# Filler products of TensorE ahead of the query and key weights' product and the first modulation, in a transformer block on eight cores

### What does this kernel compute?

```python
mod = (_silu(c) @ wmod).reshape(8, 6, 1, -1)
sa, ca, ga, sb, cb, gb = (mod[:, n] for n in range(6))
...
h = _layernorm(x) * (1 + ca) + sa
q, k, v = h @ Wq.T + bq, h @ Wk.T + bk, h @ Wv.T + bv
x = x + ga * (softmax(where(causal, -inf, q @ k.T) / sqrt(128)) @ v)
h = _layernorm(x) * (1 + cb) + sb
y = square(relu(h @ W_fc.T)) @ W_proj.T
# five steps: mem = 0.9 * mem + y - (mem > 1);  count += (mem > 1)
return x + gb * count / 5
```

### Which lines change?

Four small fillers more ahead of `q_weight`, six large ones fewer ahead of `modulation_a`, and the two single large ones around the first pair's transposes are gone. Nothing that is computed changes.

```diff
--- before.py
+++ after.py
@@ -474,13 +474,11 @@
                                   start=j == 0, stop=j == NF - 1)
                 last.then_inc(step_done, 1)
 
-            warm_up(15)
+            warm_up(19)
             q_weight()
-            keep_busy(8)
+            keep_busy(2)
             modulation_a()
-            keep_busy(1)
             t1(0)
-            keep_busy(1)
             gate_a_rows()
             q_bias_column()
             bias_rows()
```

### What did one profiled run look like?

How to read it: one execution, slowest core, us unless ns; L and a number is a source line. 1 busy time by engine, 2 the same in 40 slices (tenths; PEclk the granted TensorE clock), 3 DMA queues, 4 the chain that set the end, 5 groups by cost and what they waited for, 6 DMA issues and landing times.

```text
span 51.5 us, 1141 instructions; the slowest of 8 cores (50.0 to 51.5 us)
## 1 busy us (share of the span) xinstructions
PE 46.0 (89%) x347; PEld 42.1 (82%) x347; DVE 39.5 (77%) x157; ACT 30.4 (59%) x73; POOL 25.4 (49%) x50
## 2 busy tenths in 40 slices
PE   4999999799999999999999999999999999996000
PEld 3665379599998998899999989999999999995000
DVE  0045709999999999699997993977999089899930
ACT  0394807696968999979257677483357925800000
POOL 5807180973899000270084969530534892965100
PEclk9999999999999999999999999999999999999998
DMA  0696896000000000000000000000000000006131
GB/s 0 141 267 158 214 272 223 0 0 0 0 13 6 0 0 6 0 0 0 0 0 0 0 13 0 0 0 0 0 0 0 0 6 13 0 1 201 43 111 51
DMA packets 2598, 2.24 MB, mean 44 GB/s; under 512 B 288, under 2 KB 2336, under 8 KB 2592
## 3 DMA queue, kind: packets, MB, share of 16 engines
q1 hardware_dynamic: 1728, 1.57, 11.4%
q10 hardware_dynamic: 864, 0.59, 3.9%
HBM read 1.64 MB, written 0.52 MB: 42 GB/s over the span
## 4 chain that ended last, share of the span: by engine, by line
PE 83%; DVE 8%; ACT 4%; issue 1%
PE psum L440 16%; PE psum L473 10%; PE psum L265 9%; PE psum L267 9%; PE psum L266 9%; PE psum L429 8%; DVE spikes L910 7%; PE psum L319 7%; PE psum L323 6%; PE psum L404 3%; PE psum L448 2%; PE psum L387 2%; ACT z L609 1%; DVE y_out L917 1%; PE psum L329 1%; ACT key_h L614 1%
## 5 line engine op out<-in xcount | busy, mean ns | idle before, releaser
L910 DVE SCALAR_TENSOR_TENSOR spikes<-psum,spikes 128x128 f32<-128x128 f32 x40 | 8.9, 282 | 1.6 <-PE psum L473 1.3
L440 PE MATMUL psum<-values,probs_t 128*128 128x128 f32 x72 | 9.3, 276 | 0.0
L440 PEld LDWEIGHTS psum<-values,probs_t 128*128 128x128 f32 x72 | 8.6, 192 | 0.2 <-issue 0.2
L473 PE MATMUL psum<-wproj_sb,act 128*128 128x128 f32 x64 | 7.6, 275 | 0.0
L473 PEld LDWEIGHTS psum<-wproj_sb,act 128*128 128x128 f32 x64 | 7.4, 192 | 0.0
L662 ACT ACTIVATE relu<-psum 128x512 f32<-128x512 f32 x8 | 4.6, 597 | 3.5 <-PE psum L267 3.2
L633 ACT ACTIVATE probs<-logits,neg_max 128x128 f32<-128x128 f32 (+7 forms) x8 | 6.2, 770 | 0.8 <-DVE neg_max L848 0.8
L848 DVE CUSTOM_DVE_ANT_0 logits<-psum,mask 128x128 f32<-128x128 f32 (+7 forms) x8 | 5.7, 737 | 0.0
L265 PE MATMUL psum<-h_h,wfc_h 128*128 128x256 f32 x16 | 4.9, 303 | 0.0
L429 PE MATMUL psum<-ident,probs 128*128 128x128 f32 x36 | 4.7, 272 | 0.0
L267 PE MATMUL psum<-h_h,wfc_l 128*128 128x256 f32 x16 | 4.5, 282 | 0.0
(11 more groups left out here) (119 smaller groups left out, 111.3 us busy)
## 6 DMA issues: line engine op xcount, KB each, us to landing
x_in<-x SPq DMA_DIRECT2D x4, 128.0 KB, 4.0
out<-y_out SPq DMA_DIRECT2D x5, 64.0 KB, 1.8
wfc_sb<-w_fc_t SPq DMA_DIRECT2D x1, 256.0 KB, 5.7
wproj_sb<-w_proj_t SPq DMA_DIRECT2D x1, 256.0 KB, 5.8
mod_b_sb<-w_mod_b SPq DMA_DIRECT2D x1, 192.0 KB, 5.1
out<-y_out ACTq DMA_DIRECT2D x3, 64.0 KB, 1.7
qk_sb<-w_qk ACTq DMA_DIRECT2D x1, 129.5 KB, 2.8
mod_a_sb<-w_mod_a ACTq DMA_DIRECT2D x1, 128.0 KB, 3.5
```

The source lines that it names most:

```text
L440: last = mm(dst[:, 0:D], probs_t[t][:, k, :], values[:, k, :], start=k == 0, stop=k == t)
L473: last = mm(dst[:, i * P:(i + 1) * P], act2[c][:, j, own], wproj_sb[:, j, :], start=j == 0, stop=j == NF - 1)
L910: v.scalar_tensor_tensor(spikes[:, own, :], src, thetas[n], spikes[:, own, :], ALU.is_gt, ALU.add)\
```

### How long did it take before?

| | |
|---|---|
| time, median of 3 runs | 53.27 us (53.2 to 55.46) |
| the profiled execution's own time | 53.32 us |
| its span on the slowest core (core 3) | 51.5 us |
| spans of the 8 cores | 50.0 to 51.5 us |
| busy share of that span: PE, PEld, DVE, ACT, POOL | 89%, 82%, 77%, 59%, 49% |
| share of the chain that ended last: PE, DVE, ACT | 83%, 8%, 4% |
| fillers of 256 columns (L319) in that chain | 9% of the span |
| fillers of 512 columns (L323) in that chain | 6% of the span |

### What was expected?

TensorE was taken to set the end, by when the second token pair's transposes can start; an earlier scale column gains about 0.3 us, so 53.3 - 0.3 = 53.0 us, range 52.5 to 54.2 us.

### What happened to the run time?

Run time went up by 3.7%.

| | before | after |
|---|---|---|
| time, median of 6 runs each | 53.67 us (53.2 to 55.46) | 55.66 us (55.09 to 55.73) |
| ratio after to before | | 1.037, 95% interval 1.030 to 1.044 |
| profiled execution's span, slowest core | 51.5 us | 53.5 us |
| spans of the 8 cores | 50.0 to 51.5 us | 50.4 to 53.5 us |

The changed kernel is 3.7% slower. The ratio leaves out executions in which one die lags behind the other at a lower clock, and the medians and ranges hold all executions. Two of the six of the kernel before took 55.12 and 55.46 us; their cores are not on record.

A forecast was written before the change was run, and what follows sets the result against it.

The forecast's parts named there:

- The sum 53.3 - 0.3: Whole kernel: 53.3 us less a gain of about 0.3 us from earlier second transposes, giving 53.0 us.
- the strongest way to the other side: TensorE's clock comes late or falls back, adding 1.5 us for 54.5 us; slower by over 2% had chance 0.19.
- idle for much of 6.6 to 9.5 us: TensorE with the fillers removed: predicted to rest for much of this stretch, so its clock might come late or fall.
- some 3 us at half speed: Query and score work on TensorE: some 3 us at half speed would add 1.5 us, for 54.5 us.
- the path through the low part of the weights' product and the statistics on VectorE: VectorE reads the modulation only after these; they were to finish at 7.44 us, 0.90 us later than 6.54 us.
- the scale column: After VectorE reads the modulation: predicted at 7.44 in place of 7.76 us, with keys, next normalisation and transposes following.
- the second transposes 0.3 us earlier: The second token pair's transposes on TensorE, at 9.87 us before, follow the scale column: a gain of about 0.3 us.
- the modulation's product at about 6.3 us: TensorE, with six of eight large fillers gone: modulation near 6.3 in place of 7.39 us, about 1.1 us earlier.
- the 0.4 us of the two single fillers: Large fillers around the first pair's transposes: their 0.4 us was claimed not to be on the path setting the time.
- 0.90 us for them along TensorE's list: Four more small fillers ahead of the weights' product, at 0.224 us each, were to put it 0.90 us later.

### Why was the prediction wrong?

The predicted time was 53.0 us with a range of 52.5 to 54.2 us, and 55.66 us was measured.

- **Main cause of the measured outcome.** TensorE's granted clock fell from 1.00 to 0.50 in six of the eight cores of the profiled execution (by their mean clocks, in four to seven cores of every execution), because TensorE had too little work between 5 and 10 us, ahead of the modulation and between the first and second transposes; in the slowest profiled core it stood at 0.50 from 7.92 to 14.76 us. With only the two single large fillers around the first transposes put back, the modulation and the second transposes started at the same time as without them (6.74 and 9.46 us in the same core), the clock stayed at 1.00 and the kernel took 52.76 us in place of 55.66 us.
- **The step that failed.** The sum 53.3 - 0.3 took the clock of the kernel before as given, with nothing for a fall, and put the fall beside it as the strongest way to the other side, with 0.19 for all of slower. The prediction itself said that TensorE would be idle for much of 6.6 to 9.5 us; it did not draw the consequence. The trace for it was there: in the kernel before, TensorE waited 0.36 us, in one place, between 4 and 10 us in the slowest core. In the changed kernel it waited 0.48 us ahead of the modulation and 0.68 us ahead of the second transposes in the same core, and the clock fell to 0.50 for 3.4 us; in the slowest core it was 6.84 us.
- **Its size.** The prediction priced the fall at some 3 us at half speed, 1.5 us, for 54.5 us. (Read as 3 us of work, its own 0.22 and 0.12 us for a product would have made it 2.5 us.) One core shows just that: 3.4 us at 0.50, 1.5 us longer than the same core with the singles back (52.3 against 50.8 us). But the slowest core fell earlier and stayed low for 6.84 us, and is 2.7 us longer than with the singles back (53.5 against 50.8 us). The price fits a core that falls late, and the time is set by the worst of eight.
- **The chain, right.** The prediction followed the path through the low part of the weights' product and the statistics on VectorE, had the scale column at 7.44 us, and the second transposes 0.3 us earlier. They came at 7.35 us and 0.4 us earlier (9.46 against 9.87 us). With the clock held by the singles, that schedule took 52.76 us; 53.0 us was the sum.
- **A wait overlooked, without effect.** The prediction had the modulation's product at about 6.3 us. It started at 6.74 us, after a wait for VectorE's low part of the weights' product (m_l): it writes the bank that held that product, so the kernel makes it wait for the bank's last reader. VectorE read it only behind the statistics, at 7.35 us, so nothing came of it but 0.48 us more of rest for TensorE (0.91 us in core 1), in the stretch where the clock was lost.
- **The singles, half right.** The prediction called the 0.4 us of the two single fillers off the path. So they are: taken out of the kernel before alone they changed nothing (53.11 us, ratio 1.000). Their use was to hold the clock, and they were needed for it only where the six other large ones are missing.
- **The four small ones.** The prediction had 0.90 us for them along TensorE's list; measured 0.85 us at the product, and 0.3 us at the end when they alone were added (53.50 us), since more of the large ones after them then run at the higher clock. (In the chain of the kernel before, the small ones are 3.36 of 51.5 us, 7% of the span and not 9%.)

### What carries over to other kernels?

A filler ahead of a wait has two prices: the time by which it delays its engine's list, and what the clock does without it. Before taking fillers out, list the rests of TensorE that the new order will have, core by core, and treat a fall of the clock as part of the sum where they grow; here none was longer than 0.91 us in the slowest core and the clock still fell. Put the fillers into the rests themselves, in front of a product that waits for another engine anyway: there they cost next to nothing (four large ones ahead of the modulation and three ahead of the second transposes gave 52.87 us, against 53.16 us before), but they must come before the fall, not after (two of them ahead of the second transposes alone: 55.50 us). On eight cores, price the worst core, not the typical one.

### What did the runs show that was not expected?

- No long rest was needed. In the slowest core of the changed kernel TensorE was busy 1.62 of 3 us from 5 to 8 us, its longest single rest in that time was 0.91 us, and the clock went to 0.50 at 7.92 us.
- Parts of the change do not add up. Single fillers out: 0.0 us. Four small ones more: +0.3 us. The whole change with the singles left in: -0.4 us. All together: +2 us.
- The same program falls in some cores and not in others (cores 0 and 6 of the changed kernel's profiled execution kept 1.00 through this stretch; core 6 rested 0.90 and 0.96 us, more than core 1 with 0.91 and 0.43 us), and in a different set in each execution. The kernel before falls too, if seldom: in 3 of 32 executions some core had a mean clock of 0.966 or lower (54.3 to 55.4 us). No trace here shows what decides it.
- The granted clock's record reads 1.00 from the start, while the first products run at half speed (0.22 us each for 256 columns), and with 15 small and two large fillers and no singles three cores did so until about 13 us. The step from one product to the next (0.22 against 0.12 us for 256 columns) is the safer sign.
